# Attention with a mixture of experts on one core: side work placed by columns and in halves, the masks of the maxima moved to VectorE, loads spread, five PSUM banks dealt anew

## The edit

- The maxima of diagonal tiles have no mask matmul any more. VectorE reads the scores with `tensor_tensor_reduce`, which adds a mask from SBUF (now 128 x 512, its last `w` columns are used) to the negated scores and takes the minimum, one head at a time. Tiles off the diagonal keep `tensor_reduce`.
- `ps_ring` has three banks instead of two, `ps_s` two instead of three.
- `load_stacks` (12 loads at a group's first step) becomes `load_stack`, two loads at each of the first six steps. The eight experts' weights are loaded three a group in groups 1 to 3, not all in group 1.
- Side work is placed by a count of columns and not of slots. The experts' first product is done in four parts (a half of the columns, a half of the depth) and the last one in two, each in a slot of its own.
- Of an output tile's three additions behind the projection VectorE keeps one, two are GpSimd's. The loads start 900 columns ahead of an output tile, not six slots.

```diff
-S_BANKS = 3
+S_BANKS = 2
+R_BANKS = 3
...
-FIRST_OUT = 589
-OUT_GAP = 7
+SWITCH = 48
+COUNTS = [step_columns(s)[1] + SWITCH for s in range(NS)]
+GROUP_COUNT = sum(COUNTS)
+BEGINS = [GROUP_COUNT * n + sum(COUNTS[:s]) + COUNTS[s] * h / HG
+          for n in range(GROUPS) for s in range(NS) for h in range(HG)]
+GAP = GROUP_COUNT / EXPERTS_PER_GROUP
+def slot_at(position):
+    if position >= GROUP_COUNT * GROUPS:
+        return SLOTS + int((position - GROUP_COUNT * GROUPS) / P)
+    return sum(b <= position for b in BEGINS) - 1
...
-    return {int(FIRST_EXPERT + NS * HG * k / EXPERTS_PER_GROUP + after): k for k in range(MOE_TILES)}
+    return {slot_at(GROUP_COUNT * FIRST_MOE + GAP * (k + after)): k for k in range(MOE_TILES)}
+FIRST_OUT = GROUP_COUNT * FIRST_MOE + GAP * (MOE_TILES + 3)
+OUT_GAP = (GROUP_COUNT * (GROUPS - 0.4) - FIRST_OUT) / (TILES - LAST_OUT)
...
-SLOT_LOAD, X_TURN, X_COPY = expert_slots(-8), expert_slots(0), expert_slots(0.3)
-UP_FIRST, UP_SECOND, GATE, SILU, INNER = (expert_slots(v) for v in (2, 3, 3.5, 4.5, 5))
-H_TURN, H_COPY, DOWN, Y_COPY, SEND = (expert_slots(v) for v in (7.1, 7.4, 8.9, 9.2, 10))
-OUT_LOAD, OUT_FIRST, OUT_BIASED, OUT_TURN, OUT_HIGH, OUT_LOW = (out_slots(v) for v in (-6, -1, -1, 0, 1, 1))
+SLOT_LOAD, X_TURN, X_COPY = expert_slots(-1.6), expert_slots(0), expert_slots(0.06)
+UP = [expert_slots(v) for v in (0.25, 0.42, 0.59, 0.76)]
+GATE, SILU, INNER = expert_slots(0.82), expert_slots(0.92), expert_slots(1.05)
+H_TURN, H_COPY, DOWN = expert_slots(1.35), expert_slots(1.41), [expert_slots(v) for v in (1.66, 1.72)]
+Y_COPY, SEND = expert_slots(1.78), expert_slots(1.95)
+OUT_LOAD, OUT_FIRST, OUT_BIASED, OUT_PRE, OUT_TURN, OUT_HIGH = (out_slots(v) for v in (-9, -1, -1, 1, 0, 0.5))
...
-                    if s == 0 and n < GROUPS - 2:
-                        wait(sp, scores_done, HG * NS * n)
-                        load_stacks(sp, m, parts_dram, n + 2)
-                    if n == 1 and s < E:
-                        sp.wait_ge(scores_done, HG * (NS * n + s))
-                        load_expert(sp, a, s, w_moe[:, s], w_loaded)
+                    if s < len(Q_PARTS) and n < GROUPS - 2:
+                        wait(sp, scores_done, HG * (NS * n + s))
+                        load_stack(sp, m, parts_dram, n + 2, s)
+                    if 1 <= n < FIRST_MOE and s % 4 == 1 and (n, s) != (FIRST_MOE - 1, 9):
+                        load_expert(sp, a, 3 * (n - 1) + s // 4, w_moe[:, 3 * (n - 1) + s // 4], w_loaded)
...
-                return nc.vector.tensor_reduce(dst, src, AX.X, ALU.max, negate=True)
+                if SW * c + w < P * (j + 1):
+                    return nc.vector.tensor_reduce(dst, src, AX.X, ALU.max, negate=True)
+                wait(dve, ring_free, at - 1)
+                for r in range(heads):
+                    last = nc.vector.tensor_tensor_reduce(masked_out[:, at % 2, w * r:w * (r + 1)], src[:, r], m["mask_b"][:, SW - w:],
+                                                          -1.0, -MASKED, ALU.add, ALU.min, dst[:, r:r + 1])
+                return last
...
-                nc.vector.tensor_tensor(both[:, r], ps_out[t % 2][:, C:], biased[:, r], ALU.add).then_inc(both_ready, 1)
...
-                                            k_stack[:PR, n % STACKS, h + r, SW * c:SW * c + w], start=True, stop=not diagonal)
-                    if diagonal:
-                        last = nc.tensor.matmul(ps_ring[:, slot, w * (r + 1) - P:w * (r + 1)], m["ident_b"][:], m["mask_b"][:],
-                                                start=False, stop=True)
+                                            k_stack[:PR, n % STACKS, h + r, SW * c:SW * c + w], start=True, stop=True)
...
-                    wait(pe, ring_free, at if kind == "turn" else at - 1)
+                    wait(pe, ring_free, at if kind == "turn" else at - R_BANKS + 1)
...
-                last = nc.tensor.matmul(ps_gu[:], xt[:, k % 2, c], w_moe[:, e, c, :2 * I], start=c == 0, stop=c == KC - 1)
+                last = nc.tensor.matmul(ps_gu[:, I * side:I * (side + 1)], xt[:, k % 2, c], w_moe[:, e, c, I * side:I * (side + 1)],
+                                        start=c == 0, stop=c == KC - 1)
```

More of the change, by code:

```diff
@@ L123, in _ @@
             zeros = nc.gpsimd.memset(m["ident"][:], 0.0)
-            nc.gpsimd.memset(m["ident_b"][:], 0.0)
             nc.gpsimd.memset(m["mask_b"][:], 0.0).then_inc(built, 1)
             pool.wait_ge(built, 1)
-            for t in (m["ident"], m["ident_b"]):
-                nc.gpsimd.affine_select(out=t[:], in_=t[:], compare_op=ALU.not_equal, fill=1.0, base=0,
-                                        pattern=[[-1, P]], channel_multiplier=1)
+            nc.gpsimd.affine_select(out=m["ident"][:], in_=m["ident"][:], compare_op=ALU.not_equal, fill=1.0, base=0,
+                                    pattern=[[-1, P]], channel_multiplier=1)
             nc.gpsimd.affine_select(out=m["mask_b"][:], in_=m["mask_b"][:], compare_op=ALU.is_ge, fill=MASKED,
-                                    base=0, pattern=[[-1, P]], channel_multiplier=1)
+                                    base=SW - P, pattern=[[-1, SW]], channel_multiplier=1)
             for par in range(2):
@@ L360, in _, with load_stack @@
             rounds(pe, body)
-def load_stacks(sp, m, parts_dram, n):
+def load_stack(sp, m, parts_dram, n, part):
     view = parts_dram.rearrange("r a b (g h d) t -> a r (b g) d h t", g=NG, d=D)
     for which, (stk, parts) in enumerate(((m["q_stack"], Q_PARTS), (m["k_stack"], K_PARTS))):
-        for r, part in enumerate(parts):
-            sp.dma_start(stk[D * r:D * (r + 1), n % STACKS], view[which, part, n]).then_inc(m["stack_loaded"][n % STACKS], 16)
+        sp.dma_start(stk[D * part:D * (part + 1), n % STACKS], view[which, parts[part], n]).then_inc(m["stack_loaded"][n % STACKS], 16)
 def route_phase(nc, m, parts_dram):
@@ L393, in _ @@
             for n in range(2):
-                load_stacks(sp, m, parts_dram, n)
+                for part in range(len(Q_PARTS)):
+                    load_stack(sp, m, parts_dram, n, part)
         @block.gpsimd
@@ L555 @@
 TAIL_SLOTS = 16
-FIRST_EXPERT = FIRST_MOE * NS * HG
+SWITCH = 48
[3 more added lines that the diff above has]
+          for n in range(GROUPS) for s in range(NS) for h in range(HG)]
 EXPERTS_PER_GROUP = 9
-FIRST_OUT = 589
-OUT_GAP = 7
+GAP = GROUP_COUNT / EXPERTS_PER_GROUP
 LAST_OUT = 8
 OUT_RING = 4
+def slot_at(position):
+    if position >= GROUP_COUNT * GROUPS:
+        return SLOTS + int((position - GROUP_COUNT * GROUPS) / P)
+    return sum(b <= position for b in BEGINS) - 1
@@ L564, in expert_slots @@
 def expert_slots(after):
-    return {int(FIRST_EXPERT + NS * HG * k / EXPERTS_PER_GROUP + after): k for k in range(MOE_TILES)}
[L568 to L571, removed]
-def out_slots(after):
-    return {out_start(t) + after: t for t in range(TILES)}
-SLOT_LOAD, X_TURN, X_COPY = expert_slots(-8), expert_slots(0), expert_slots(0.3)
@@ L579 @@
-UP_FIRST, UP_SECOND, GATE, SILU, INNER = (expert_slots(v) for v in (2, 3, 3.5, 4.5, 5))
-H_TURN, H_COPY, DOWN, Y_COPY, SEND = (expert_slots(v) for v in (7.1, 7.4, 8.9, 9.2, 10))
-OUT_LOAD, OUT_FIRST, OUT_BIASED, OUT_TURN, OUT_HIGH, OUT_LOW = (out_slots(v) for v in (-6, -1, -1, 0, 1, 1))
-OUT_PROJECT, OUT_BOTH, OUT_RESULT, OUT_STORE = (out_slots(v) for v in (3, 4, 5, 5))
+    return {slot_at(GROUP_COUNT * FIRST_MOE + GAP * (k + after)): k for k in range(MOE_TILES)}
+FIRST_OUT = GROUP_COUNT * FIRST_MOE + GAP * (MOE_TILES + 3)
@@ new lines @@
+OUT_GAP = (GROUP_COUNT * (GROUPS - 0.4) - FIRST_OUT) / (TILES - LAST_OUT)
+def out_slots(after):
+    starts = [FIRST_OUT + OUT_GAP * t for t in range(TILES - LAST_OUT)] + [
+        GROUP_COUNT * GROUPS - 120 * v for v in (12, 9, 6, 3, 0, -2, -4, -6)]
+    return {slot_at(v + 100 * after): t for t, v in enumerate(starts)}
+SLOT_LOAD, X_TURN, X_COPY = expert_slots(-1.6), expert_slots(0), expert_slots(0.06)
+UP = [expert_slots(v) for v in (0.25, 0.42, 0.59, 0.76)]
+GATE, SILU, INNER = expert_slots(0.82), expert_slots(0.92), expert_slots(1.05)
@@ L585, in core_phase @@
+H_TURN, H_COPY, DOWN = expert_slots(1.35), expert_slots(1.41), [expert_slots(v) for v in (1.66, 1.72)]
+Y_COPY, SEND = expert_slots(1.78), expert_slots(1.95)
+OUT_LOAD, OUT_FIRST, OUT_BIASED, OUT_PRE, OUT_TURN, OUT_HIGH = (out_slots(v) for v in (-9, -1, -1, 1, 0, 0.5))
+OUT_LOW, OUT_PROJECT, OUT_TWO, OUT_RESULT, OUT_STORE = (out_slots(v) for v in (1.5, 3, 4.5, 5, 6))
 def core_phase(nc, m, a, parts_dram, xn_dram, slots_dram, attn_dram, y_dram, out):
@@ L596, in core_phase @@
         neg_late, max_rest = sb("neg_late", [P, 2, HG, QT // 2]), sb("max_rest", [HG * QT, P])
-        recip = sb("recip", [P, 2, 4, HG])
+        recip, masked_out = sb("recip", [P, 2, 4, HG]), sb("masked_out", [P, 2, SW], BF16)
         heads_t = sb("heads_t", [P, 2, 4, GC])
@@ L601, in core_phase @@
         xt, ht = sb("sx", [P, 2, KC, P]), sb("sh", [P, 2, KC, P])
```

(89 more changed lines are left out.)

## The program it belongs to

```python
xn = layernorm(x)
q, k, v = heads(xn @ Wq + bq), heads(xn @ Wk + bk), heads(xn @ Wv + bv)
s = where(tril, q @ k.T / sqrt(16), -inf)          # per batch and head, 1024 x 1024
attn = concat(softmax(s) @ v) @ Wo + bo
logits = xn @ Wr; top2, selected = top_k(logits, 2); p = softmax(top2)
moe = sum over the two e: p_e * ((clip(silu(xn @ Wg[e]), -7, 7) * (xn @ Wu[e])) @ Wd[e])
out = x + attn + moe
```

## Baseline

| what | value |
|---|---|
| time, median of three | 1079.16 us (1078.98 to 1083.0) |
| profiled execution | 1073.56 us, span of the trace 1071.9 us |
| mean granted TensorE clock | 0.923 of full speed |
| PE busy | 900.1 us, 84% |
| VectorE (DVE) busy | 612.7 us, 57% |
| ScalarE (ACT) busy | 525.3 us, 49% |
| GpSimd (POOL) busy | 334.3 us, 31% |
| maxima L895 (DVE) | 278.2 us + 108.9 us |
| mask matmuls L1007 (PE) | 103.1 us, 512 of 226 ns |
| scores, maxima, sums on PE (L1033, L1004, L1047) | 250.1, 253.8, 170.3 us |
| experts' matmuls (L1064, L1081) | 149.2, 76.4 us |
| share of the chain that ended last | PE 57%, DVE 10%, DMA 6%, issue 6%, ACT 3% |

### Profiler output for the unedited kernel

The page is one execution under the profiler, slowest core; times in us unless marked ns, Lnnn a source line. Parts: engine busy times, 40 slices in busy tenths (PEclk is TensorE's granted clock), DMA queues, the critical chain, the costliest instruction groups (busy, mean ns, idle before and its releaser), DMA issues.

```text
span 1071.9 us, 16665 instructions
## 1 busy us (share of the span) xinstructions
PE 900.1 (84%) x5298; PEld 445.5 (42%) x5298; DVE 612.7 (57%) x1255; ACT 525.3 (49%) x1238; POOL 334.3 (31%) x430
## 2 busy tenths in 40 slices
PE   0778808896799999999999999999999978689884
PEld 0667602232233344444444444444444434234343
DVE  4776568875477546454555645455564547477233
ACT  1343500454456555555555555555555546356562
POOL 5343510354466221212222121222212123233343
PEclk9998955799789999999999999999999989899886
DMA  5577892559958515224151412515152154533353
GB/s 171 195 267 244 272 146 51 109 143 271 233 154 168 114 46 90 55 54 91 46 99 45 101 45 54 92 46 99 45 89 56 45 110 122 115 100 114 109 163 98
DMA packets 110945, 125.05 MB, mean 117 GB/s; under 512 B 30224, under 2 KB 87824, under 8 KB 110864
## 3 DMA queue, kind: packets, MB, share of 16 engines
q1 hardware_dynamic: 97680, 92.49, 38.3%
q0 software_dynamic: 8960, 27.34, 7.9%
q10 hardware_dynamic: 4224, 4.19, 1.2%
HBM read 71.35 MB, written 52.24 MB: 115 GB/s over the span
## 4 chain that ended last, share of the span: by engine, by line
PE 57%; DVE 10%; DMA 6%; issue 6%; ACT 3%; SPq 2%; POOL 1%; DVEq 0%; POOLq 0%; ACTq 0%
PE ps_gu L1064 12%; PE ps_o L1047 12%; PE ps_ring L1004 10%; PE ps_s L1033 8%; PE ps_x L1081 6%; DVE neg_max L895 3%; PE ps_x L1075 2%; DMA we<-heads_scratch 2%; PE ps_ring L1007 2%; DVE neg_late L895 2%; PE ps_ring L1017 2%; DMA slots_scratch<-rows,slot 1%; PE ps_x L1057 1%; PE ps_x L1110 1%; PE ps_gu L1110 1%
## 5 line engine op out<-in xcount | busy, mean ns | idle before, releaser
L877 ACT ACTIVATE prob<-ps_s 128x512 f32<-128x512 f32 (+3 forms) x768 | 357.1, 494 | 323.0 <-PE ps_s L1033 321.0
L895 DVE TENSOR_REDUCE neg_max<-ps_ring 128x1 f32<-128x512 f32 (+3 forms) x432 | 278.2, 667 | 178.6 <-PE ps_ring L1007 94.8
L1004 PE MATMUL ps_ring<-k_stack,q_stack 96*128 96x512 bf16 (+3 forms) x768 | 253.8, 353 | 38.5 <-PEq L374 11.3
L1033 PE MATMUL ps_s<-q_stack,k_stack 99*128 99x512 bf16 (+3 forms) x768 | 250.1, 341 | 5.2 <-DMA q_stack<-max_part 4.0
L1047 PE MATMUL ps_o<-prob,v_ext 128*32 128x512 f32 (+3 forms) x1536 | 170.3, 517 | 10.7 <-POOL prob L798 9.6
L798 POOL TENSOR_SCALAR_AFFINE_SELECT prob<-prob 128x512 f32<-128x512 f32 x128 | 81.5, 641 | 236.2 <-ACT prob L877 231.9
L765 POOL DMA_INDIRECT y_scratch<-slot_out,slot_in x72 | 70.0, 972 | 269.3 <-ACT slot_out L840 259.2
L895 DVE TENSOR_REDUCE neg_late<-ps_ring 128x1 f32<-128x512 f32 (+3 forms) x176 | 108.9, 638 | 76.5 <-PE ps_ring L1007 73.9
L1064 PE MATMUL ps_gu<-we,sx 128*128 x288 | 149.2, 606 | 0.0
L1004 PEld LDWEIGHTS ps_ring<-k_stack,q_stack 96*128 96x128 bf16 x768 | 76.3, 99 | 149.9 <-DVE neg_max L895 77.2
L1033 PEld LDWEIGHTS ps_s<-q_stack,k_stack 99*128 99x128 bf16 x768 | 74.1, 100 | 132.1 <-ACT prob L877 55.5
(11 more groups left out here) (145 smaller groups left out, 974.5 us busy)
## 6 DMA issues: line engine op xcount, KB each, us to landing
parts_scratch<-part SPq DMA_DIRECT2D x96, 128.0 KB, 2.6
q_stack<-parts_scratch SPq DMA_DIRECT2D x96, 128.0 KB, 4.6
k_stack<-parts_scratch SPq DMA_DIRECT2D x96, 128.0 KB, 7.1
slots_scratch<-we POOLq DMA_DIRECT2D x8, 1156.5 KB, 7.9
slot_in<-slots_scratch SPq DMA_DIRECT2D x72, 128.5 KB, 2.1
rows<-xn_scratch SPq DMA_DIRECT2D x32, 256.0 KB, 3.8
we<-y_scratch SPq DMA_DIRECT2D x32, 256.0 KB, 2.9
we<-in_x SPq DMA_DIRECT2D x8, 512.0 KB, 4.8
```

The source lines that it names most:

```text
L877: nc.scalar.activation(prob[:, s % P_SETS, h, :w], ps_s[:, U % S_BANKS, :w], ACT.Exp, scale=SCALE).then_inc(exp_done, 1)
L895: return nc.vector.tensor_reduce(dst, src, AX.X, ALU.max, negate=True)
L1004: last = nc.tensor.matmul(ps_ring[:, slot, w * r:w * (r + 1)], q_stack[:PR, n % STACKS, h + r, P * j:P * (j + 1)], k_stack[:PR, n % STACKS ...
L1033: nc.tensor.matmul(ps_s[:, U % S_BANKS, :w], k_stack[:SR, n % STACKS, h, P * i:P * (i + 1)], q_stack[:SR, n % STACKS, h, first:first + w], ...
```

## Forecast, written ahead of the run

TensorE was taken to bound the kernel while the experts run, with loads as the second term. Gains of 15 + 5 + 12 + 6 less 8 us gave 30 us less, 1049 us, range 1026 to 1075.

## Timing with the edit

The edit cost 4.1% of the run time.

The changed kernel takes 1119.99 us, the median of four runs (1116.48 to 1130.82), beside 1079.07 us for the kernel before: a ratio of 1.041, with a 95% interval of 1.0307 to 1.0512. It is 41 us slower. The forecast was 1049 us.

What follows compares the result with a forecast made beforehand.

Steps and rivals of the forecast that it cites:

- a mask matmul is worth 0.06 us, 15 us in all there: Groups with experts: each of 32 mask matmuls a group holds TensorE 0.06 us; removing them gains 15 us over eight groups.
- The 5 us outside the stage: Groups before and after the experts, where TensorE waits more: removing the other 256 mask matmuls gains only 5 us.
- VectorE pays some 1.4 us a group and has room: Diagonal tiles: one operation a head, about 0.14 us fixed and 1.06 ns an element, adds some 1.4 us a group.
- a reduction at half rate: Groups without experts: half-rate `tensor_tensor_reduce` costs VectorE some 11 us more a group, giving 1090 us; slower had chance 0.10.
- Spreading the loads gives back 12 us before the experts and 6 us at the output tiles: Spread loads shorten chain transfers: about 12 us from two at 250 to 300 us, 6 us from one at 913 us.
- two long transfers on the chain: Transfers of 9.36 and 9.56 us between 250 and 300 us, DMA engines 0.97 busy; spreading returns about 12 us.
- Two banks of scores, more pieces and shorter delays together lose 8 us: Less TensorE lead over ScalarE and more operand switches, against shorter delays in a slot: 8 us of loss booked.

## Afterwards

### Why the prediction was wrong

**The main cause.** The new places of the experts' side work cost more than all the rest of the change gains. With that side work alone put back to its old slots and pieces, and masks, banks, loads and output tiles left new, the kernel took 1061.8 us: 58 us less than the changed kernel, and 1.4% less than the one before. The stage with experts fell from 554.4 to 483.6 us (493.8 us before).

**The mechanism.** An expert tile's first product goes to one PSUM bank, which the tile before it holds until its second VectorE operation (`inner`) is done. All engines work down one list of slots. In the old places the first product stood two slots (48 times of 71) or three (23 times) behind that operation. In the new ones it stands in the same slot (24 times), in the next (31 times) or two behind (16 times). VectorE comes to `inner` only after that slot's row maximum, which itself waits for TensorE's matmul of the slot; so with the two in one slot TensorE waits about as long as a maximum and `inner` take, 0.68 + 0.41 us, and a little more: 1.42 us at 587 us in the trace of the changed kernel. It happened 32 times for 37.6 us, and it follows the slots: 24 of the waits are 1.3 to 1.6 us long, three a group, as often as the two share a slot; the other eight, one a group, are of 0.64 us, where the product stands in the next slot. While a wait lasts nothing is written for the other engines either. The Trainium skill, page "Perfetto Trace Analysis", section "Tensor Engine Instruction (MATMUL, LD_WEIGHTS)", says that ScalarE, VectorE and GpSimd take their instructions strictly first in, first out, and TensorE only pulls weight loads ahead. The trace agrees: `silu`, a maximum and `inner` ran at 585.70, 586.04 and 586.65 us in the order of the program, though `inner` was what TensorE stood for.

**How far that is shown.** Moving only the first product's parts later, so that none shared a slot with `inner`, took those waits away, with 6.6 us of waits of the same product for ScalarE's copy of `sx`, and gave 1091.0 us and a stage of 517.9 us: 36.5 of the 70.8 us. Of these 23.2 us are idle time, since 17 us of waiting for `inner` came back at its transpose, and 13.3 us are busy time. The other 34 us go with the rest of the experts' places and pieces, which were not taken apart; the first product's pieces are a small part of them, since with that product whole the stage changed by 3.6 us. With the parts moved later TensorE still waits 20.4 us for `inner` at its transpose, which the new places put one slot behind it 32 times of 72 (31 waits of up to 0.8 us), and 18.1 us for ScalarE's `slot_out` (9.5 and 12.4 us with the old places). The second wait has the same pattern: the new places put the transpose of an expert tile's rows eight times in the very slot in which `slot_out` frees its bank, and eight of its waits are of 1.11 us, while with the old places none is over 0.51 us. With the parts moved later TensorE's idle time in the stage is 49.0 us against 29.3 us with the old places; the rest of the difference is busy time. Placing by columns shortens the way by itself: where columns are wide an expert tile's share is four slots and not 5.33 (tiles start at slots 305, 309 and 314 for instance), while the chain of product, `gate`, `silu`, `inner` and the next product has as many links as before. That this, and not the fractions alone, makes the distances short follows from the list of slots; no run separated the two.

**The clock.** The granted clock of the stage was 1.00 before, 0.96 after and 1.00 with the old places back. It follows the waits: up to the idle 1.42 us before 587.31 us the granted clock was 1.00, and in the 3.19 us behind them it was 0.56, most of that time at the lower of the two levels (1.2 and not 2.4 GHz), so that a score matmul took 0.63 us, not 0.38. Not every wait does it: behind 1.42 us of idle time at 379 us the clock stayed at 1.00. The Trainium skill, page "TensorE: Matmul & The Clock Gate", Part 1, calls the lower of two clock levels the default, which activity lifts; the fall behind the idle time at 587 us agrees with it. Of the 70.8 us 42.9 are idle time and 27.9 us are busy time, of which the slower clock is a part: in the two runs with the first product whole TensorE was busy for 475.7 us with the new places, at a clock of 0.97, and for 454.3 us with the old ones, at 1.00.

**Point by point.**

- *TensorE bounds the stage, and a mask matmul is worth 0.06 us, 15 us in all there.* Right in kind. With only the masks moved the stage took 11.2 us less (482.6 against 493.8 us). The term was 4 us too large: TensorE's busy time fell by 13.9 us, and 2.7 us went into waits. The 5 us outside the stage were not found: the whole kernel gained 10 us, 1.0% (0.2 to 1.9%).
- *VectorE pays some 1.4 us a group and has room.* The rate was right: 0.69, 0.55, 0.42 and 0.29 us for 512, 384, 256 and 128 elements. Each operation brings a read of the accumulator of 0.08 us that was not counted, but the read lies inside the time of its operation and costs nothing on top. VectorE's busy time rose by 17.1 us in the kernel with the masks alone (629.8 against 612.7 us), 1.1 us a group, and TensorE's waits for the maxima in the stage hardly changed (7.8 against 6.6 us). The route that the forecast gave for a slower kernel, a reduction at half rate, did not happen.
- *Spreading the loads gives back 12 us before the experts and 6 us at the output tiles.* With the loads alone spread the experts started 15.6 us later in the profile, and the last part took 12.4 us less; the time was 1.0006 of the time before. The failed step is that two long transfers on the chain were taken for a burst that could be smoothed. The bytes ahead of the experts stay the same, and by 360 us no more of them had passed (from 180 us on 28.0 MB, and 30.2 MB in the changed kernel, against 30.3 MB before). With the stacks loaded in pieces over six steps the maxima of a later group waited for the last pieces: TensorE stood 34.0 us for `k_stack`, where it had not before, and 27.1 to 34.5 us in every kernel with that spread. How much of the 15.6 us is the spread's is open: in the changed kernel the experts started at 359.2 us, as before, and runs of the same code differ there by 10 us. That the pieces came too late is read from the trace; no run tried another order. At the output tiles the spread was worth twice the forecast, and with all of the change that part took 201.3 us, 18 us less.
- *Two banks of scores, more pieces and shorter delays together lose 8 us.* This is the step that decided the forecast, and the one that failed. Neither banks nor pieces cost much in the stage: with the banks put back it took 556.6 us, with the product whole 550.8 us, against 554.4. The third item, the new places with their shorter delays in a slot, was taken for a gain and was the loss: with the old places and pieces back the stage took 70.8 us less and the kernel 58 us less. The forecast booked 8 us for all three and had no term for TensorE's wait for `inner`. It had not counted how many slots lie between the operation that frees `ps_gu` and the matmul that needs it, although both lists stood in the diff.

### What to carry to other kernels

When side work is hung into a list that several in-order engines share, count for each buffer the slots between the operation that frees it and the one that takes it, before any durations. Here two slots left waits of 0.5 us at most, one slot up to 0.8 us and none up to 1.6 us each time, although all engines had time to spare on average. Spreading loads helped where a small load stood behind twelve others (at the output tiles TensorE's waits for it fell from 17.4 to 7.6 us) and not where the same bytes had to pass before a deadline. There one would look which load is needed first; no run tried that.

### What the runs showed of the hardware

`tensor_tensor_reduce` with scores in PSUM and a bf16 mask in SBUF took as long as `tensor_reduce` alone (689 against 687 ns on average for 512 elements). Each `tensor_tensor_reduce` leaves a second instruction of 0.08 us that reads the accumulator out, and it hides in the first: four operations of 128 elements in a row, of 0.28 to 0.29 us each, start 0.21 to 0.22 us apart, each at the very time of the read before it:

```profile
720.97 0.08 DVE L920 DVE_READ_ACCUMULATOR2_ANT neg_max<- 128x1 f32 x1
720.97 0.28 DVE L920 CUSTOM_DVE_ANT_0 masked_out<-ps_ring,mask_b 128x128 bf16<-128x128 f32 x1
721.18 0.08 DVE L920 DVE_READ_ACCUMULATOR2_ANT neg_max<- 128x1 f32 x1
721.18 0.28 DVE L920 CUSTOM_DVE_ANT_0 masked_out<-ps_ring,mask_b 128x128 bf16<-128x128 f32 x1
```

A short wait of TensorE can be followed by the lower clock: it was idle from 585.90 to 587.31 us, and the clock granted from there to 590.50 us was 0.56.

The split of the first product of 512 columns into two of 256 changed the stage by less than 4 us in 550, though it doubled the weight loads of that line from 288 to 576.
